# Projection weights loaded in fourths, each held back until a named projection group has ended

### What is the reference?

```python
xn = _layernorm(x)
q, k, v = xn @ Wq, xn @ Wk, xn @ Wv                     # 16 heads of 128
attn = softmax(where(mask, -inf, q @ k.T) / sqrt(128))  # causal, window 2048
s = (attn @ v) @ Wo
xq = activation_quant(rms_norm(xn))
f = ((silu(xq @ sign(W_g).T)) * (xq @ sign(W_u).T)) @ sign(W_d).T
out = x + s * silu(f)
```

### What does the change do?

The quarters of the weights that GpSimd loads with one DMA of 128 x 8192 are loaded with four of 128 x 2048. The first fourth waits as the quarter did; the second, third and fourth wait for 4, 8 and 12 further projection units (q, k) or 1, 3 and 5 (v) (`after`), and stand between the loads of keys and values in GpSimd's order. The load of values of head `a + 3` moves ahead of the k quarter for groups 1 and 2. TensorE waits for all four parts (64 instead of 16) before it starts the first unit that uses the quarter.

```diff
-                        e.wait_ge(s_w[base], 16 * (n if base == WA else n + 1))
+                        e.wait_ge(s_w[base], 64 * (n if base == WA else n + 1))
...
-            def load_quarter(kind, g):
+            def load_fourth(kind, g, c, after=0):
+
                 base, n = QUARTER[kind, g]
                 if (kind, g) in FREED:
-                    e.wait_ge(s_pg, FREED[kind, g])
-                e.dma_start(out=AR[:, base:base + 8192],
-                            in_={"k": wk, "v": wv, "q": wq}[kind][g]).then_inc(s_w[base], 16)
+                    e.wait_ge(s_pg, FREED[kind, g] + after)
+                e.dma_start(out=AR[:, base + c * 2048:base + (c + 1) * 2048],
+                            in_={"k": wk, "v": wv, "q": wq}[kind][g, :, c * 2048:(c + 1) * 2048]
+                            ).then_inc(s_w[base], 16)
...
-            load_quarter("v", 0)
+            for c in range(4):
+                load_fourth("v", 0, c)
...
-            load_quarter("k", 1)
+            for c in range(4):
+                load_fourth("k", 1, c)
...
                 load_values(a)
+                load_fourth("q", g, 0)
                 load_keys(a + 1)
-                load_quarter("q", g)
+                load_fourth("q", g, 1, 4)
                 if g == 1:
                     e.wait_ge(s_tq, CT - OT0)
                 load_values(a + 1)
+                load_fourth("q", g, 2, 8)
+                load_fourth("q", g, 3, 12)
                 load_keys(a + 2)
                 load_values(a + 2)
-                load_quarter("v", g)
+                load_fourth("v", g, 0)
+                load_fourth("v", g, 1, 1)
+                load_fourth("v", g, 2, 3)
                 load_keys(a + 3)
+                load_fourth("v", g, 3, 5)
                 if g < 3:
-                    load_quarter("k", g + 1)
+                    load_values(a + 3)
+                    load_fourth("k", g + 1, 0)
+                    load_fourth("k", g + 1, 1, 4)
+                    load_fourth("k", g + 1, 2, 8)
+                    load_keys(a + 4)
+                    load_fourth("k", g + 1, 3, 12)
                 else:
                     for n in range(4):
                         load_weights(n)
-                load_values(a + 3)
-                load_keys(a + 4)
+                    load_values(a + 3)
+                    load_keys(a + 4)
```

### What does the profiler show before the change?

One profiled execution on the slowest core, in us unless ns is written; L12 is line 12 of the kernel. 1 busy time (PEld: TensorE's weight loads), 2 busy tenths in 40 slices (PEclk: granted clock), 3 DMA queues, 4 the chain that ended last, 5 costly groups with the idle time before them and its releaser, 6 DMA issues.

```text
span 2602.2 us, 37293 instructions; the slowest of 8 cores (2575.4 to 2602.2 us)
## 1 busy us (share of the span) xinstructions
PE 2492.4 (96%) x13185; PEld 1236.8 (48%) x13344; DVE 1259.6 (48%) x2081; ACT 1105.0 (42%) x1032; POOL 371.8 (14%) x454
## 2 busy tenths in 40 slices
PE   6987899999999899999999999999999999999999
PEld 3544354554545455555555444444444444444444
DVE  3464265665656466556666323667667660101011
ACT  4665232333333233357777401544545443333231
POOL 0000000000000000000000000554554551000000
PEclk9998999999999999999999999999999999999999
DMA  8732745535474646746555668556666568767471
GB/s 219 211 122 81 187 90 104 118 70 134 108 127 80 122 94 123 168 126 106 114 114 92 131 128 160 100 89 106 107 114 111 103 116 216 179 143 168 82 172 48
DMA packets 249973, 323.91 MB, mean 124 GB/s; under 512 B 146112, under 2 KB 187584, under 8 KB 245312
## 3 DMA queue, kind: packets, MB, share of 16 engines
q0 software_dynamic: 38432, 163.60, 34.7%
q1 hardware_dynamic: 72736, 99.18, 12.0%
q10 hardware_dynamic: 138624, 58.74, 11.7%
HBM read 358.68 MB, written 63.44 MB: 162 GB/s over the span
## 4 chain that ended last, share of the span: by engine, by line
PE 82%; DMA 5%; DVE 4%; ACT 3%; issue 3%; ACTq 1%; DVEq 0%
PE sc L557 13%; PE sc L624 11%; PE pa L398 10%; PE pa L394 9%; PE pa L557 5%; PE pa L624 4%; DMA AR<-AR 4%; PE pav L473 4%; PE sc L421 4%; PE sc L398 3%; PE pa L494 3%; PE sc L394 3%; PE sc L533 3%; PE pav L557 3%; PE pa L511 3%
## 5 line engine op out<-in xcount | busy, mean ns | idle before, releaser
L1066 ACT ACTIVATE AR<-AR 128x2048 f16<-128x2048 bf16 (+1 forms) x192 | 360.0, 1907 | 286.5 <-DMA AR<-wd 196.2
L398 PE MATMUL pa<-AR 128*128 128x512 bf16 x1536 | 365.0, 385 | 0.1
L557 PE MATMUL sc<-AR 128*128 128x512 f16 x1552 | 341.3, 379 | 0.0
L749 DVE CUSTOM_DVE_ANT_0 sc<-sc,MASK 128x1920 f32<-128x1920 f32 x128 | 277.0, 2164 | 111.4 <-PE sc L421 108.3
L1050 ACT COPY AR<-pav 128x1024 bf16<-128x1024 bf16 x95 | 96.1, 1012 | 518.8 <-PE pav L428 468.5
L624 PE MATMUL sc<-AR 128*128 128x512 bf16 x1254 | 284.7, 379 | 1.4
L1041 ACT ACTIVATE AR<-sc,smx 128x2176 bf16<-128x2176 f32 x128 | 265.9, 2077 | 37.1 <-DMA AR<-AR 30.8
L394 PE MATMUL pa<-AR 128*128 128x512 bf16 x1122 | 264.9, 381 | 1.4
L557 PEld LDWEIGHTS sc<-AR 128*128 128x128 f16 x1552 | 151.9, 98 | 183.0
L398 PEld LDWEIGHTS pa<-AR 128*128 128x128 bf16 x1536 | 144.1, 99 | 153.2 <-issue 7.9
L930 DVE TENSOR_TENSOR AR<-AR,SIL 128x512 f32<-128x512 f32 x32 | 22.0, 688 | 396.7 <-ACT SIL L1142 396.7
(11 more groups left out here) (121 smaller groups left out, 2957.9 us busy)
## 6 DMA issues: line engine op xcount, KB each, us to landing
AR<-wg POOLq DMA_DIRECT2D x64, 512.0 KB, 5.9
AR<-wu POOLq DMA_DIRECT2D x64, 512.0 KB, 7.3
AR<-wd POOLq DMA_DIRECT2D x64, 512.0 KB, 6.6
AR<-x_tm ACTq DMA_DIRECT2D x16, 1024.0 KB, 8.0
d_v<-AR SPq DMA_DIRECT2D x24, 512.0 KB, 3.8
d_k<-AR SPq DMA_DIRECT2D x24, 512.0 KB, 5.5
AR<-d_k POOLq DMA_DIRECT2D x16, 768.0 KB, 7.4
AR<-d_v POOLq DMA_DIRECT2D x16, 768.0 KB, 8.5
```

The lines of the kernel that those rows point to most:

```text
L398: mm = e.matmul(bank, AR[:, w0:w0 + 128], tokens(0, b if kind == "k" else 4 + b, k), start=(k == 0), stop=(k == DC - 1))
L557: mm = e.matmul(BANK[m % 8], f16(w0 + k * 128, 128), a[:, k], start=(k == 0), stop=(k == 7))
L749: chain(e.tensor_tensor_reduce(SC[:, 128:2048], SC[:, 128:2048], MASK[:, 128 * t + 128:128 * t + 2048], -SCALE, 3e38, ALU.add, ALU.min, sm ...
L1066: e.sign(out, AR[:, w0:w0 + 2048]).then_inc(s_sign, 1)
```

### How fast was the old version?

| what | before |
|---|---|
| time, median of 3 | 2604.17 us |
| the profiled execution's own time | 2604.0 us |
| its span, slowest core (core 4) | 2602.2 us |
| spans of the 8 cores | 2575.4 to 2602.2 us |
| mean granted TensorE clock of the cores | 0.985 to 0.991 |
| TensorE busy | 2492.4 us (96%) |
| VectorE, ScalarE busy | 1259.6 us, 1105.0 us |
| loads of a whole quarter (2048 KB): wv, wk, wq | 16.1, 13.2, 19.7 us from issue to landing (medians) |
| loads of keys and of values (768 KB each), of queries (256 KB) | 7.4, 8.5, 7.6 us |
| transposes by DMA | 128, median 4.2 us to landing |

### What happened to the run time?

Faster: a run takes 1.3% less time than it did.

The changed kernel took 2571.74 and 2573.45 us; its ratio to the kernel before is 0.9872, with a 95% interval of 0.984 to 0.9904. (The median over all its runs, 2661.64 us, holds runs in which one die ran at a lower clock; all times and ratios from here on leave such runs out.) Against 2604 us the ratio is about 33 us gained, where 41 were forecast.

The account below looks back on a forecast made before the run. TensorE was taken as the bound of the projection and softmax stage. From 2604 us, 44 us of losses come back and 3 us of short stops stay: 2604 - 44 + 3 = 2563 us, range 2548 to 2586 us.

Parts of the forecast that it names:

- 44 us of lost matmuls in five places: Projection and softmax stage: 9.8, 9.3, 7.4, 5.7 and 11.9 us lost after bursts of loads; nearly all expected back.
- No new wait for the weights of groups 1 to 3: Held-back q, k and v fourths: each due several projection groups before first use, so no new weight wait.
- 3 us for stops that would be left: Projection and softmax stage: some 3 us of short stops remain after the change, added to the forecast time.
- the size of the largest new burst: Beside q: 2.25 MB at once instead of about 4.5; a 2.75 MB burst at 463.73 us had stopped nothing.
- the work behind the stage move forward unchanged: After the projection and softmax stage: TensorE-bound work moves forward with the stage; no separate size given.
- The rival: Transposes suffer from any load: 24 small q and v loads, 2 us each, cost 48 us, about 2608; no separate chance.

### Why was the prediction right in its mechanism and short in its sum?

**The cause of the gain.** TensorE, the bound of the projection and softmax stage, used to stop where a whole quarter of q or v met the loads of keys and values: the transposes of the probabilities by DMA then landed late (up to 24.9 us, 4.2 as a rule), ScalarE waited for them and TensorE for ScalarE or for the transpose itself. The change removes this by keeping loads apart, and only in small part, if at all, by making them small. With the fourths issued back to back in the old order the ratio of the time to that before was 0.9996 (95% interval 0.9981 to 1.0011), nothing; with whole quarters kept apart from keys and values it was 0.9864 (0.9834 to 0.9894), as much as the 0.9872 of the change itself. That is the main result, and it is what the prediction argued.

**A rule that would have explained it otherwise.** The Trainium skill, in DMA: Bandwidth & Descriptors, section Queues, rings and completion order, says that each DMA engine goes round the queues that have work, one packet at a time. By that rule, if its packets are those that the profile counts, smaller packets on GpSimd's queue would let the transposes through more often, and splitting alone should help. The profiles count 38432 packets for the same bytes on that queue with whole quarters and 42752 with fourths, held back or not. The traces leave room for a part of the gain only: ScalarE waited 18.0 us for transposes in the mean of the cores with fourths back to back, against 24.7 before, 10.9 with the change and 6.3 with whole quarters kept apart, and the time with fourths back to back was that of the kernel before.

**What was expected to come back, and did.** The prediction counted 44 us of lost matmuls in five places on the slowest core and expected nearly all of it back. In the mean of the cores the stage gave back 33.6 us in the segments with q, k and v, and on core 4, the slowest before, the span fell by 51 us, from 2602.2 to 2550.8. q and v each carry about half: q alone in fourths gave 0.9947, v alone 0.9938. No new wait for the weights of groups 1 to 3 appeared, as expected.

**The step that was mis-sized.** The prediction allowed 3 us for stops that would be left. Between the issues of a q or k quarter and the next v quarter the mean core still loses some 7 us against the shortest pass of any core, and core 0, the slowest, about 8. The prediction took the size of the largest new burst (values, one fourth, keys and queries, 2.25 MB) as the test, and on the slowest core the two later bursts of this kind (at 569 and 843 us) do no harm: TensorE is busy 31.00 of 31 us and 30.00 of 30. It didn't look at what else is issued where the later fourths were put. Those of q and k wait for 4, 8 and 12 units; every fourth unit a finished block of 512 KB is stored, and near 8 (k) and 12 (q) units the next keys and queries become due. So the last fourth of q and the third of k meet a store and 1 MB of keys and queries within 4 us. On core 3 of the changed kernel (start, duration, engine, what):

```profile
348.39 0.53 POOL L1282 DMA_DIRECT2D AR<-wq  x1 [18.04 <-PE pa L398]
...
350.09 1.23 ACTq L1058 DMA_TRANSPOSE AR<-AR  x1
350.63 23.04 SPq L1159 DMA_DIRECT2D d_k<-AR  x2
351.39 0.53 POOL L1294 DMA_DIRECT2D AR<-d_k  x1 [2.47 <-PE sc L421]
351.91 0.55 POOL L1295 DMA_DIRECT2D AR<-d_q  x1
...
369.31 2.08 ACT L1041 ACTIVATE AR<-sc,smx 128x2176 bf16<-128x2176 f32 x1 [5.79 <-DMA AR<-AR]
...
371.62 1.97 PE L421 MATMUL sc<-AR 128*128 128x512 bf16 x5 [5.27 <-ACT AR L1041]
```

The exponential waits 5.8 us for the transpose that was issued at 350.09, and the scores wait 5.3 us for the exponential; the five matmuls then take 1.97 us where 1.08 is usual. (The merged line of the store holds two of them, the second near 373 us.) On core 0, the slowest, the same meeting at 622 us cost 2.1 us. With the later fourths of q and k moved off the stores, ten of 16 passes from the issue of k to that of v took 228.9 us or less, the time of a pass without a stop, against one of 16 with the change's numbers; but another part then fell behind a burst and cost one core 9.2 us, so the mean of the second of the two segments (231.7 us) didn't change.

**What the prediction left out.** Splitting the very first v quarter costs something: TensorE waits 3.2 to 4.1 us for it on all eight cores, against at most 1.7 us before, and the first product starts at 31.2 us instead of 29.0 in the mean. That is 2.2 us, and the start of the stage is later by 1.7 us in the mean. Where the first v quarter was loaded whole, with the q loads alone in fourths, that wait was at most 1.6 us.

The prediction also counted the stops of one core only, the slowest before, and let the work behind the stage move forward unchanged. That core came to 2550.8 us, some 10 us below what the count gives for its span (2602.2 - 44 + 3), and another core sets the time now. Core 0 gained 38.2 us from the issue of q in group 1 to that of the feed-forward weights and lost 9.6 again outside: 2.4 before, 2.6 and 4.5 behind, where its stop beside the second four feed-forward weights took 8.0 us instead of 3.7. When the changed kernel ran again in the later series, the mean core was only 0.5 us longer in each of the last two than the kernel before (56.6 and 1515.2 us against 56.1 and 1514.7), so most of that belongs to one execution; its cause stays open. That the time came within some 10 us of 2563 is in part luck: the core that was counted gained more than forecast, and the one that sets the time gained less.

**The rival.** The way to a slower time was that transposes suffer from any load, so that many small ones would cost as much as a few large. Here they don't: the v fourths of 0.5 MB, one to two units apart, leave the v segments at 39.9 us on every core.

### What carries over to other kernels?

Where a short transfer with a deadline shares the DMA engines with bulk loads, count the bytes that are issued within its time to land, over all queues, stores included; moving loads apart in time gave the whole gain here, and splitting them alone none that the time shows. When parts are held back to fixed points of the program, list what other transfers are tied to the same points: here multiples of four units were already the points of the stores. A load that the first matmul waits for is better left whole (here 2.2 us).

### What did the runs show of the hardware?

A very small store can take longer than a large one. The store of 4 KB of single scale values (1,024 elements that don't lie side by side) took 9.0 to 19.5 us to land in the traces of this case, where the stores of keys and of values, 512 KB each, took 3.8 to 8.8 us in the median on the slowest cores before and after. The longest was on core 0 of the changed kernel, issued at 798 us beside no load of weights, 0.45 us behind a store of 512 KB; of the three rows, the DMA engines are busiest and move least in the one behind it (busy us, counts, clock, DMA share, GB/s as above; the share adds up the times of packets and can pass 1):

```profile
785.00:800.00 15.00, 15.00 (x89) 7.70 (x88) 8.83 (x17) 6.16 (x6) 0.00 (x0) 1.00 0.59 116
800.00:815.00 15.00, 15.00 (x93) 7.92 (x91) 10.07 (x18) 4.09 (x4) 0.00 (x0) 1.00 1.32 27
815.00:830.00 15.00, 13.26 (x81) 7.08 (x80) 7.37 (x15) 5.24 (x5) 0.00 (x0) 1.00 0.62 77
...
818.00 1.91 PE L473 MATMUL pav<-AR 128*128 128x256 bf16 x16 [1.74 <-DMA AR<-AR]
```

A share of 1.32 at 27 GB/s, and a transpose that TensorE waits 1.74 us for. That this store is the cause is read from the coincidence, and it isn't the rule: of the 64 cores in the traces of this case, TensorE waited for ScalarE or a transpose in the 25 us behind this store on 10 only, 0.5 to 1.7 us each.

Cores of one die can be granted different clocks at the same time. In the execution with whole quarters kept apart, cores 4 and 5 showed 0.81 from 280 to 345 us, and cores 6 and 7 of the same die 1.00; from 400 to 1060 us all four showed 1.00, with TensorE busy over 98% of the time. The two at 0.81 came out some 20 us later than the others. What sets it stays open.
